# Products of an identity by block 1's weights, into an unread bank, in TensorE's gaps

## The edit

A new helper multiplies the bf16 identity by block 1's weights `w1k` (128 x 512, bf16) into a bank of `F` whose result nobody reads. In block 1 it is called at up to five places of a step: five products behind the bias and residual, three behind the ranks, four behind the transposes of the split query, twelve behind the logits, and ten in the last step. Ahead of each run of experts TensorE waits until all rows are written and does 22 such products.

```diff
@@ -1487,6 +1487,11 @@
                     ins = mm(F[:, 0, e:NE], ones_b[:, :], count[0][:, e:e + 1].broadcast_to([P, NE - e]), start=(e == 0), stop=(e == NE - 1))
                 ins.then_inc(first_psum, 1)
 
+            def keep_clock(n):
+
+                for _ in range(n):
+                    mm(F[:, 0, :], identb[:, :], w1k[:, :], start=True, stop=True)
+
             def project_weights():
 
                 pe.wait_ge(setup_dve, 3)
@@ -1506,14 +1511,18 @@
                     pe.wait_ge(x1g_ready, g + 1)
                     mm(TB[own][:, :], ident[:, :], zg[own].rearrange("p t c -> p (t c)"), start=True, stop=False)
                     mm(TB[own][:, :], ones_f, gb[0:1, B2, :].unsqueeze(1).broadcast_to([1, GT, C]), start=False, stop=False)
+                    if g > 0:
+                        keep_clock(5)
                     if g > 1:
                         rank_group(g - 2)
+                        keep_clock(3)
                     pe.wait_ge(qsplit_ready, g + 1)
                     for t in range(GT):
                         ins = tr(TA[own][:, :].bitcast(BF16)[:, t * P:(t + 1) * P], q_split[own][:, t, :], identb[:, :])
                     ins.then_inc(qt_psum, 1)
                     if g == 0:
                         pe.wait_ge(weights_ready, 2)
+                    keep_clock(4)
                     pe.wait_ge(qt_ready, g + 1)
                     for c in range(FC):
                         if g > 1 and c == 3:
@@ -1530,13 +1539,16 @@
                 if late:
                     if not tail:
                         rank_group(g - 2)
+                        keep_clock(10)
                     pe.wait_ge(xf_ready, g)
                     four_transposes(TA[other], lambda t: rows_all[:, (g - 1) * GT + t, 0:C], xft_psum)
                     pe.wait_ge(xft_ready, g)
                     for t in range(GT):
                         ins = mm(TA[other][:, t * NE:(t + 1) * NE], xft[other][:, t * P:(t + 1) * P], wrt[:, :], start=True, stop=True)
                     ins.then_inc(logit_psum, 1)
-                    if not tail:
+                    if tail:
+                        keep_clock(12)
+                    else:
                         rank_group(g - 1)
 
             run_groups(pe, first_block)
@@ -1573,6 +1585,10 @@
                                 turn(i + s, 1 - s)
                             down(i, s, e)
 
+                for q in range(2):
+                    pe.wait_ge(xs_written[q], 16 * SLOTS * NT // 2 * (run + 1))
+                for _ in range(22):
+                    mm(F[:, 1, :], identb[:, :], w1k[:, :], start=True, stop=True)
                 turn(0, 0)
                 with pe.Fori(0, NE // 2 - 1) as k:
                     pair(k)
```

## The program it belongs to

```python
x = x + block1(_layernorm(x))
x = x + experts(_layernorm(x))
x = x + attention(_layernorm(x))
x = x + experts(_layernorm(x))

def block1(x):                                # C = 128, nq = 16, 512 hidden
    attn_out = cumprod(cos(x in 16 heads of 8))
    x1 = layer_norm(x + attn_out, gamma1, beta1)
    q = cumprod(cos(x1[..., :nq]))
    h = einsum('btq,fq->btf', q, w1) + b1
    return layer_norm(x1 + einsum('btf,cf->btc', relu(h), w2) + b2, gamma2, beta2)

def experts(x):                               # 8 experts, top 2, 512 hidden
    topk_vals, topk_idx = top_k(x @ Wr.T, 2)
    sort_idx = argsort(topk_idx.reshape(-1)); rev = sort_idx // 2
    chunks = x[rev].reshape(8, S // 8, D)
    h = gelu(einsum('ecd,edf->ecf', chunks, W1), approximate=False)
    eo = einsum('ecf,efd->ecd', h, W2).reshape(S, D)
    return zeros.at[rev].add(eo * softmax(topk_vals)[sort_idx])
```

## Where the time went without the edit

| what | value |
|---|---|
| median of 3 runs | 718.86 us (717.84 to 719.48) |
| the profiled execution's own time | 722.07 us |
| its span in the trace | 720.3 us |
| mean granted clock of TensorE | 0.842 |
| TensorE (PE) busy | 511.7 us, 71% |
| VectorE (DVE) busy | 462.5 us, 64% |
| ScalarE (ACT) busy | 362.6 us, 50% |
| GpSimd (POOL) busy | 379.7 us, 53% |

### One profiled run, no edit

The page is one execution under the profiler, slowest core; times in us unless marked ns, Lnnn a source line. Parts: engine busy times, 40 slices in busy tenths (PEclk is TensorE's granted clock), DMA queues, the critical chain, the costliest instruction groups (busy, mean ns, idle before and its releaser), DMA issues.

```text
span 720.3 us, 10821 instructions
## 1 busy us (share of the span) xinstructions
PE 511.7 (71%) x3468; PEld 392.3 (54%) x3475; DVE 462.5 (64%) x1679; ACT 362.6 (50%) x584; POOL 379.7 (53%) x483
## 2 busy tenths in 40 slices
PE   1657777772069999944789888888863079999940
PEld 1425454441059999943446565655533069999940
DVE  7788888854425445434899999999834425445415
ACT  2456666642026546512888788778722026546510
POOL 5223777767627777650122064456564627677650
PEclk9966777775569999985899999999985569999985
DMA  7993101111123433422101011000010123433319
GB/s 198 419 427 145 35 31 35 34 32 38 47 57 100 140 102 112 127 70 86 30 30 30 1 57 42 24 31 24 27 39 26 43 57 101 138 107 108 97 46 344
DMA packets 33629, 65.51 MB, mean 91 GB/s; under 512 B 7592, under 2 KB 17072, under 8 KB 31536
## 3 DMA queue, kind: packets, MB, share of 16 engines
q1 hardware_dynamic: 22672, 39.22, 15.8%
q0 software_dynamic: 10912, 25.74, 11.4%
HBM read 28.45 MB, written 36.49 MB: 90 GB/s over the span
## 4 chain that ended last, share of the span: by engine, by line
PE 50%; DVE 21%; issue 9%; POOL 8%; ACT 7%; DMA 4%; SPq 1%; POOLq 0%; DVEq 0%
PE TB L1455 21%; POOL xs_dram L489 5%; PE F L1446 4%; PE F L1448 4%; PE F L1447 4%; PE TA L1441 3%; DVE pair L1265 2%; PE TA L1662 2%; PE F L1605 2%; PE TB L1695 1%; DVE x_all L1279 1%; PE TA L1632 1%; ACT hid L649 1%; DVE x_all L1295 1%; DVE stats_a L1231 1%
## 5 line engine op out<-in xcount | busy, mean ns | idle before, releaser
L546 POOL DMA_INDIRECT y_dram<-pair,scatter_idx x128 | 125.2, 978 | 59.9 <-issue 39.1
L1455 PE MATMUL TB<-ew,hid 128*128 128x128 f32 x1024 | 119.6, 275 | 0.0
L1455 PEld LDWEIGHTS TB<-ew,hid 128*128 128x128 f32 x1024 | 116.9, 192 | 0.4 <-ACT hid L685 0.4
L685 ACT ACTIVATE hid<-F 128x1024 f32<-128x1024 f32 x64 | 65.6, 1025 | 88.9 <-PE F L1448 88.9
L818 DVE CAST xt_part<-TA 128x512 fp32r<-128x512 f32 x32 | 22.1, 691 | 106.1 <-PE TA L1441 106.1
L489 POOL DMA_INDIRECT xs_dram<-features,slot_idx x64 | 63.2, 987 | 22.5 <-issue 22.5
L489 POOL DMA_INDIRECT xs_dram<-row_buf,slot_idx x64 | 63.7, 995 | 20.9 <-issue 20.9
L1446 PE MATMUL F<-xt_part,ew_part 128*128 128x512 f32 x128 | 54.8, 428 | 3.0 <-DVE xt_part L819 3.0
L1448 PE MATMUL F<-xt_part,ew_part 128*128 128x512 f32 x128 | 52.0, 407 | 0.0
L1447 PE MATMUL F<-xt_part,ew_part 128*128 128x512 f32 x128 | 51.4, 402 | 0.0
L1441 PE MATMUL TA<-ident,pair 128*128 128x128 f32 x128 | 20.4, 284 | 43.0 <-DMA pair<-xs_dram,gather_all 43.0
(11 more groups left out here) (310 smaller groups left out, 1257.7 us busy)
## 6 DMA issues: line engine op xcount, KB each, us to landing
xs_dram<-features SPq DMA_DIRECT2D x16, 1056.0 KB, 23.7
ew<-in_L_ffn_W SPq DMA_DIRECT2D x32, 256.0 KB, 3.3
y_in<-y_dram SPq DMA_DIRECT2D x16, 256.0 KB, 2.9
features<-y_dram SPq DMA_DIRECT2D x16, 256.0 KB, 5.5
x_all<-in_L_attn_a_x SPq DMA_DIRECT2D x8, 256.0 KB, 5.7
y_dram<-pair,scatter_idx POOLq DMA_INDIRECT x128, 2.2
out_dram<-x_all SPq DMA_DIRECT2D x8, 256.0 KB, 5.8
xs_dram<-features,slot_idx POOLq DMA_INDIRECT x64, 2.3
```

The costliest lines, as they stand in the source:

```text
L546: g.indirect_dma_start(y_dram[:, :], bass.IndirectOffsetOnAxis(scatter_idx[s][:, t:t + 1], 0), expert_out[s][:, t, :], None).then_inc(scat ...
L685: a(hid[s][:, 2 * half:2 * half + 2, :], F[:, 2 * half:2 * half + 2, :], ACT.Gelu).then_inc(eh_ready, 1)
L1455: ins = mm(dst[:, t * P:(t + 1) * P], hidden(c, t), w(c), start=(t == 0 and c == 0 and not onto), stop=(t == GT - 1 and c == 3))
```

## Expected

The prediction took block 1 to be bound by one chain of TensorE, ScalarE and VectorE, slowed by TensorE's clock. From 718.9 us it took 8.4 us for block 1 and 5.0 us for the experts: 705.5 us, range 699 to 714 us.

## Measured

Change in run time: -0.52%.

| | before | after |
|---|---|---|
| median (8 runs each) | 718.38 us (717.72 to 719.83) | 714.34 us (713.12 to 718.17) |
| ratio, 95% interval | | 0.9948 (0.9933 to 0.9963) |
| the profiled execution's own time, its span | 722.07 us, 720.3 us | 718.17 us, 716.4 us |
| mean granted clock | 0.842 | 0.898 |

The change gains 4.0 us, 0.5%, where 13.4 us were forecast.

A forecast was written before the change was run, and what follows sets the result against it.

The forecast's parts named there:

- 8.4 us of the 13.4: Block 1: 1.2 us saved in each of seven groups, 8.4 us in all.
- 5.0 us were forecast: Start of both runs of experts: 2.5 us gained in each, 5.0 us together.
- the clock would come up and the down product shrink by 1.6 us: Block 1: about 1.6 us a group is clock, the down product taking 5.16 us against 3.57 us in the experts.
- 1.2 us of it would be given back in each of seven groups: Block 1: VectorE's own waits for TensorE, estimated at about 1.2 us a group, are saved in seven groups.
- VectorE could give back at most 1.9 us: Block 1: VectorE, busy 16.10 of 18 us, limits the gain to at most 1.9 us a group.
- block 1's gain would pass whole to GpSimd's sends: End of block 1: all 8.4 us passes to GpSimd's row sends, which follow the last group.
- the additions cost nearly nothing at full clock: Block 1: once the clock is up, the added products, about 0.22 us each at the upper level, cost nearly nothing.
- the 22 products fit ahead of the experts: Ahead of the experts: the 22 products take 7.2 us within 8.5 us between last row write and first transposes.
- the expert products would then start at full clock: Start of each run of experts: nine products gain 0.21 us each and the transposes 0.6 us, 2.5 us.
- the 2.5 us forecast: Each run of experts: the gain from its first products and transposes running at the upper clock, 2.5 us.

## Afterwards

### Why the prediction failed

**The main cause.** The forecast gave block 1 8.4 us of the 13.4. Measured alone, the products in block 1 bring TensorE's clock from 0.72 to 1.00 and gain nothing in time: 720.2 us against 719.13 us, ratio 1.0013 (0.9991 to 1.0034). A chain through GpSimd, ScalarE and VectorE, without TensorE, was as long as TensorE's there, 17.2 us a group, and stayed so (17.17 us) when TensorE became faster. With the 22 products ahead of each run of experts alone the kernel took 714.33 us (five executions), ratio 0.9919 (0.9891 to 0.9948): the 4.0 us of the change come from there, where 5.0 us were forecast.

**That the clock would come up and the down product shrink by 1.6 us** was right in kind: the clock is 1.00 in block 1 from the third group to the eighth, and the product takes 3.84 us instead of 5.16 us, 1.3 us less.

**That 1.2 us of it would be given back in each of seven groups** is the step that failed. Over the last four groups the down product started every 17.22 us before and every 17.08 us after: 0.13 us a group. The forecast took VectorE's waits for TensorE for time that TensorE could give back. But a wait names only what came last. VectorE's next input, x1 scaled by ScalarE behind a root on GpSimd, was ready 0.03 us ahead of the moment at which VectorE came to it, and within its own chain did not get earlier: from GpSimd's root for the next norm to the start of the scaling it is 6.89 us before and 6.92 us after. So the waits, 3.5 us in three groups for TensorE, became 3.8 us for ScalarE. Between its root for the next norm and its root for x1 GpSimd issues three row sends. With the new products in block 1 and the three cut to two the period went to 16.74 us; with GpSimd's root for x left out besides, it stayed at 16.73 us; with VectorE's statistics of x left out too, it went to 16.40 us. Without the new products the same relief left it at 17.14, 17.11 and 17.08 us. Three chains thus lay within 0.5 us: TensorE's at the mixed clock (17.1 to 17.2), GpSimd's order with root and scaling (17.1), VectorE's sequence with the same root and scaling (16.7).

**That VectorE could give back at most 1.9 us**, from its busy 16.1 of 18 us, was a bound and no estimate: its idle time is a wait inside a chain. The Trainium skill, "Perfetto Trace Analysis", section "Optimization Strategy", says to find the gaps on the engine under study and what semaphore each waits for. The trace agrees: VectorE's two gaps of up to 0.8 and 0.5 us a group ended with TensorE. What they were worth was then decided by the input that had come 0.03 us before the last one.

**That block 1's gain would pass whole to GpSimd's sends** holds for what there was. Block 1 and routing are 2.3 us shorter in the traces: 1.2 us come up to the start of the last group's down product (132.0 and 132.5 us from block 1's first product without the products there, 130.8 to 131.3 us with them), and 1.1 us behind it, where no other chain overlaps (6.80 us from its start to GpSimd's root before, 5.66 us after). Where the pace in between did improve, with the three sends cut to two, GpSimd had one send more at the end and took 1.7 us back (34.15 us instead of 32.46 us from its last root for `rstd_s` to the first gather).

**Why the 2.3 us are not in the time of the products in block 1 alone.** Its trace loses about as much behind: all twelve first products of the first experts at some 0.43 us where the traces without any of the products have seven to nine, and this run of experts is 1.0 to 1.5 us longer; and 1.5 to 1.8 us at the attention's start, where the clock falls inside 64 small products, which take 5.1 us instead of 3.66 us. Five of the six traces with the products in block 1 show this fall, and one of the five without them. That one is the profile of the kernel before; against it 1.3 us of the gain are left in the trace (696.0 us from block 1's first product to the end, against 697.3 us), which the median does not show. Whether block 1 brings the fall about, by when it ends, is open; no run isolates it.

**That the additions cost nearly nothing at full clock** held; the first groups, where four took 1.91 us at the low clock against a wait of 0.8 us, paid for theirs: from the second group's first product to the third's it is 18.0 us instead of 16.9 us.

**That the 22 products fit ahead of the experts** held: they took 5.9 to 7.4 us, and the gathered rows came later. **That the expert products would then start at full clock** held in some executions only: in three traces with the 22 products, the clock held in two of six runs of experts. In the profiled execution the clock came up, and after waits of 2.07 and 1.51 us, with four transposes between them, it was down again; all twelve products started some 0.43 us apart, at a granted clock of 0.50. In the trace with the 22 products alone, with waits of 0.95 and 1.51 us, it held: 0.23 us apart, at 1.00. Where it held, a run of experts took 2.1 to 2.4 us less, close to the 2.5 us forecast. How often it held in the timed executions no trace shows; six of the eight of the whole change had a mean clock of 0.906 to 0.909 and the profiled one 0.898, which suggests that it held there more often. The Trainium skill, "TensorE: Matmul & The Clock Gate", section "What's actually happening", gives the clock two levels, 1.2 and 2.4 GHz; the starts 0.43 and 0.23 us apart are those two.

With both waits filled by more products the trace is at full clock in both runs of experts, yet the time was 715.17 us, no shorter than with the whole change (714.34 us, measured on another occasion). This is not settled. Each kernel has one trace, and what precedes block 1's first product alone varies by 2.1 us between executions.

### What to carry to other kernels

Before crediting a faster engine with a wait that it ends, look at what the waiting engine needs next and when that was ready: here a second input came 0.03 us ahead of need, and 1.3 us off a product moved the period by 0.13 us. Where several chains are of nearly equal length, as the three here, relief of one is worth the distance to the next. Products that keep a clock up pay where TensorE alone sets the time, as at the experts' start, and a gap between them and the work they are for can lose what they gained.

### What was unexpected of the hardware

- The granted clock fell across waits of 2.07 and 1.51 us with 0.66 us of transposes between, and likewise with 1.94, 1.86 and 1.64 us as the first wait, but held with 0.95 and 0.49 us as the first, and in block 1 across waits of 0.3 to 1.0 us many times.
- After 13.5 to 14.4 us of idle time the clock came up after different times: ahead of the experts the 22 products took 5.93 us in one trace, 6.90 us in another and 7.42 us in a third.
- The same 64 small products at the attention's start took 3.66 us or 5.0 to 5.3 us from trace to trace, by where the clock fell.
